# Moving two elementwise steps of a Mamba and mixture-of-experts layer off VectorE: marks to ScalarE, a first difference to GpSimd

### Which function is being tuned?

```python
h = _layernorm(x)
xz = h @ W_in.T;  x_inner, z = split(xz)
x_conv = silu(depthwise_causal_conv(x_inner, w_conv, b_conv))
delta, Bm, Cm = split(x_conv @ W_x.T, [256, 272])
delta = softplus(delta @ W_dt.T + b_dt)
state = exp(delta * A) * state + B * x_conv        # a scan over 256 steps, 16 states
y = (einsum(state, C) + x_conv * D) * silu(z)
x = x + _layernorm(y @ W_out.T)
h = _layernorm(x)
scores = softmax(h @ router_w.T + router_bias);  topk_scores, topk_idx = top_k(scores, 4)
out = sum_k topk_scores_k * expert[topk_idx_k](h) + shared_expert(h)
x = x + _layernorm(out)
```

### What was edited?

The marks of units 6 to 11, one VectorE comparison a unit (`is_equal`, L1689), become ScalarE work in the body of the same unit, u = b + 3: for each of 4 picks and 4 tiles one `Abs(pick - expert)` over 32 columns, and then `Relu(1 - that)` over all 512 columns into `picked`. Units 0 to 5 keep their form, a GpSimd subtraction and an Abs and a Relu of ScalarE. The first difference of units 1 to 8 moves from VectorE, where it read the projection in PSUM, to GpSimd, which reads an SBUF copy: `csb`, until now 32 partitions for the stored C part, is widened to all 96. TensorE's second half of the delta projection, which overwrites that PSUM bank, waits in those units for the copy and not for the difference. Units 0 and 9 to 15 keep the difference on VectorE.

```diff
@@ -201,7 +201,7 @@
             dtmp = msb("dtmp", [P, NH, UT])
             r1 = msb("r1", [96, UT])
             r2 = msb("r2", [96, UT])
-            csb = msb("csb", [2 * NS, UT])
+            csb = msb("csb", [96, UT])
             bcs = msb("bcs", [96, 2, UT], BF16)
             selb = msb("selb", [3 * 2 * NS, 2 * NS, P], BF16)
             bcv = msb("bcv", [P, NH])
@@ -396,6 +396,11 @@
                         stage_of(v)[:, n // TOPK, :], None).then_inc(scattered(v)[0], 16)
 
             NWD = 18
+
+            def rest_on_pool(f):
+
+                return 0 < f <= ROUTE_AT[0]
+
             XA, XB = 9 * TPU, TILES
 
             def slot_rows(dram, g):
@@ -763,7 +768,7 @@
                     if o == 0:
                         pe.wait_ge(s_sz[1], f + 1)
                     else:
-                        pe.wait_ge(s_r1, f + 1)
+                        pe.wait_ge(*((s_cev, f + 1) if rest_on_pool(f) else (s_r1, f + 1)))
                     for h in range(NH):
                         t = pe.matmul(PD[o][:], wdelta[:, h, o * P:(o + 1) * P], xc[:, f % 2, h, :],
                                       start=h == 0, stop=h == NH - 1)
@@ -1094,12 +1099,24 @@
                     act.activation(I8F[:, mine, :], i8s[:, :, 0:TOPK], ACT.Copy).then_inc(s_keep, 1)
 
                 def mark(b):
-                    if not has(b) or PART_OF[b] > 0:
-                        return
-                    act.wait_ge(s_away, b + 1)
-                    act.activation(away, away, ACT.Abs).then_inc(s_abs, 1)
+                    if not has(b) or PART_OF[b] == NPART - 1:
+                        return
+                    q = PART_OF[b]
+                    at = (b - PARTS[q][0]) * TPU
+                    if q == 0:
+                        act.wait_ge(s_away, b + 1)
+                        act.activation(away, away, ACT.Abs).then_inc(s_abs, 1)
+                    else:
+                        act.wait_ge(s_keep, 2 * (b + 1))
+                        act.wait_ge(s_oh, b)
+                        act.wait_ge(s_idx, q)
+                        for k in range(TOPK):
+                            for j in range(TPU):
+                                t = act.activation(away[:, k, :, j], ief[:], ACT.Abs, scale=-1.0,
+                                                   bias=I8F[:, b * TPU + j, k:k + 1])
+                        t.then_inc(s_abs, 1)
                     act.wait_ge(s_abs, b + 1)
-                    act.activation(picked[:, :, :, b * TPU:(b + 1) * TPU], away, ACT.Relu,
+                    act.activation(picked[:, :, :, at:at + TPU], away, ACT.Relu,
                                    scale=-1.0, bias=1.0).then_inc(s_oh, 1)
 
                 def x2_moments(b):
@@ -1229,7 +1246,8 @@
                     act.activation(bcs[:, f % 2, :], PA[0:96, :], ACT.Copy).then_inc(s_hi, 1)
                     if f > 0:
                         act.wait_ge(s_cst, 16 * f)
-                    act.activation(csb[:], PA[0:2 * NS, :], ACT.Copy).then_inc(s_cev, 1)
+                        act.wait_ge(s_r1, f)
+                    act.activation(csb[:], PA[0:96, :], ACT.Copy).then_inc(s_cev, 1)
 
                 def middle_parts(f):
                     if not has(f):
@@ -1465,6 +1483,15 @@
                     pool.wait_ge(s_rs, b + 1)
                     pool.tensor_tensor(nm[:], ng[:], rs[:], ALU.mult).then_inc(s_nm, 1)
 
+                def first_rest(f):
+                    if not has(f) or not rest_on_pool(f):
+                        return
+                    pool.wait_ge(s_hi, f + 1)
+                    pool.wait_ge(s_cev, f + 1)
+                    pool.wait_ge(s_mid, f)
+                    pool.wait_ge(s_bcs, f)
+                    pool.tensor_tensor(r1[:], csb[:], bcs[:, f % 2, :], ALU.subtract).then_inc(s_r1, 1)
+
                 def low_rest(f):
                     if not has(f):
                         return
@@ -1532,6 +1559,7 @@
                     times_c(u, 3)
                     bias_of_norm(nng, nrs, nnm, s_nng, s_nrs, s_nnm, u - 2)
                     scatter_some(u, 3)
+                    first_rest(u + 1)
                     times_c(u, 4)
                     softplus_sum(u + 1, 0)
                     scatter_some(u, 4)
@@ -1600,7 +1628,7 @@
                                       ALU.mult).then_inc(s_cl, 1)
 
                 def first_rest(f):
-                    if not has(f):
+                    if not has(f) or rest_on_pool(f):
                         return
                     dve.wait_ge(s_hi, f + 1)
                     dve.wait_ge(s_cev, f + 1)
@@ -1688,11 +1716,6 @@
                     dve.wait_ge(s_keep, 2 * (first + end))
                     return dve.tensor_tensor(picked[:, :, :, begin * TPU:end * TPU], experts_of((end - begin) * TPU),
                                              picks_of(first, begin, end), ALU.is_equal)
-
-                def mark_unit(b):
-                    if has(b) and 0 < PART_OF[b] < NPART - 1:
-                        q = PART_OF[b]
-                        mark(q, b - PARTS[q][0], b + 1 - PARTS[q][0]).then_inc(s_oh, 1)
 
                 def route_views(q):
 
@@ -1779,7 +1802,6 @@
                         x_mean(2 * TPU, XB, 4)
                     chunk(u, 4)
                     gate(u - 1, 1)
-                    mark_unit(u - 3)
                     for k in range(5, ROUTE_CHUNK):
                         chunk(u, k)
                     route(u)
```

### What does the profiler show before the change?

How to read it: one execution, slowest core, us unless ns; L and a number is a source line. 1 busy time by engine, 2 the same in 40 slices (tenths; PEclk the granted TensorE clock), 3 DMA queues, 4 the chain that set the end, 5 groups by cost and what they waited for, 6 DMA issues and landing times.

```text
span 1570.7 us, 20128 instructions
## 1 busy us (share of the span) xinstructions
PE 1398.1 (89%) x5560; PEld 807.8 (51%) x5560; DVE 1313.8 (84%) x1702; ACT 971.2 (62%) x2138; POOL 1170.0 (74%) x743
## 2 busy tenths in 40 slices
PE   5988999999999699888988968788999999999996
PEld 2334444444444244333433423257889889976664
DVE  7999999999999999999999999963743456556767
ACT  5658779779778476775875936556454444433455
POOL 1567677777777399998998958987677767777774
PEclk9999999999999899999999988999999999999998
DMA  6322433333333224242322212386767767742332
GB/s 206 108 79 110 142 102 128 124 120 119 115 133 112 84 93 154 93 166 73 120 88 102 93 64 90 105 307 177 216 192 206 197 191 200 199 110 79 108 100 86
DMA packets 172793, 207.80 MB, mean 132 GB/s; under 512 B 17682, under 2 KB 137234, under 8 KB 163730
## 3 DMA queue, kind: packets, MB, share of 16 engines
q1 hardware_dynamic: 154290, 169.28, 33.6%
q0 software_dynamic: 16384, 33.59, 7.2%
q10 hardware_dynamic: 2016, 3.67, 0.8%
HBM read 129.40 MB, written 77.07 MB: 131 GB/s over the span
## 4 chain that ended last, share of the span: by engine, by line
PE 39%; issue 19%; POOL 17%; DVE 15%; ACT 9%; SPq 1%; DVEq 0%; DMA 0%; ACTq 0%; POOLq 0%
POOL ARENA L1489 9%; DVE RB L1620 6%; POOL xs_scratch L394 6%; PE RB L1009 6%; PE Y L804 5%; PE RB L1033 4%; PE PAB L1009 4%; PE RB L984 3%; ACT ARENA L1271 3%; DVE ARENA L1626 3%; PE PAB L735 3%; PE Y L1022 2%; PE Y L998 2%; PE RB L968 2%; PE RB L970 2%
## 5 line engine op out<-in xcount | busy, mean ns | idle before, releaser
L1489 POOL TENSOR_TENSOR ARENA<-ARENA 128x2048 f32<-128x2048 f32 x127 | 575.8, 4533 | 155.9 <-DVE ARENA L1626 154.6
L1626 DVE TENSOR_TENSOR_SCAN ARENA<-ARENA,RB 128x1024 f32<-128x1024 f32 x256 | 585.4, 2287 | 10.7 <-DVE RB L1620 2.1
L804 PE MATMUL Y<-ARENA,idf 128*128 128x512 f32 x1024 | 492.8, 604 | 5.8 <-POOL ARENA L1489 5.4
L1271 ACT ACTIVATE ARENA<-dl,Aneg 128x510 f32<-128x510 f32 x512 | 336.4, 710 | 140.8 <-DVE ARENA L1626 139.7
L1567 POOL DMA_INDIRECT rows<-ys_scratch,IDX x256 | 244.5, 955 | 91.2 <-issue 81.6
L1620 DVE TENSOR_TENSOR RB<-xc,RB 128x1024 f32<-128x1024 f32 x256 | 309.9, 1211 | 0.1
L804 PEld LDWEIGHTS Y<-ARENA,idf 128*128 128x128 f32 x1024 | 194.2, 193 | 185.1 <-issue 146.9
L785 PE MATMUL RB<-bcs,selb 96*128 96x512 bf16 x512 | 157.7, 390 | 101.2 <-DVE ARENA L1626 93.7
L394 POOL DMA_INDIRECT xs_scratch<-stage,IDX x144 | 145.1, 1007 | 67.2 <-issue 34.6
L785 PEld LDWEIGHTS RB<-bcs,selb 96*128 96x128 bf16 x512 | 42.5, 99 | 263.2 <-DVE ARENA L1626 166.8
L394 POOL DMA_INDIRECT xs_scratch<-hsb,IDX x112 | 111.7, 997 | 37.7 <-issue 33.5
(11 more groups left out here) (187 smaller groups left out, 2080.6 us busy)
## 6 DMA issues: line engine op xcount, KB each, us to landing
ARENA<-c_scratch SPq DMA_DIRECT2D x64, 1024.0 KB, 4.7
xs_scratch<-zrow SPq DMA_DIRECT2D x88, 256.0 KB, 6.5
xg<-xs_scratch SPq DMA_DIRECT2D x88, 256.0 KB
ys_scratch<-yo SPq DMA_DIRECT2D x88, 256.0 KB
xn_scratch<-xn SPq DMA_DIRECT2D x16, 256.0 KB, 2.4
xn2T_scratch<-xn2T SPq DMA_DIRECT2D x16, 256.0 KB
ARENA<-in_gate_upT SPq DMA_DIRECT2D x4, 1024.0 KB, 10.3
rows<-ys_scratch,IDX POOLq DMA_INDIRECT x256, 2.5
```

The costliest lines, as they stand in the source:

```text
L804: t = pe.matmul(Y[h][:], idf[:], state[k % H_RING][:, i * UT:(i + 1) * UT], start=False, stop=p == NPAIR - 1 and i == NP2 - 1)
L1271: t = act.activation(a[:, i, :, 1:SEQ], dl[:, u % 2, h, :, 1:SEQ], ACT.Exp, scale=Aneg[:, h, n:n + 1])
L1489: pool.tensor_tensor(state_pair[p % (H_RING // NH)], state_pair[p % (H_RING // NH)], Cq[n % CQ_RING][:, at_c:at_c + CW].unsqueeze(1).to_br ...
L1626: dve.tensor_tensor_scan(state[k % H_RING], decay[k % A_RING], RB[k % 2][:], 0.0, ALU.mult, ALU.add).then_inc(s_scan, 1)
```

### How fast was the old version?

| | |
|---|---|
| time before, median of 3 runs | 1574.79 us (1574.57 to 1575.15) |
| profiled execution, its own time | 1572.66 us |
| span of the profiled execution | 1570.7 us |
| PE busy | 1398.1 us (89%) |
| DVE busy | 1313.8 us (84%) |
| POOL busy | 1170.0 us (74%) |
| ACT busy | 971.2 us (62%) |
| mean granted TensorE clock | 0.975 of full speed |

### What did the forecast say?

The prediction took VectorE as the bound in the scan. Moving the differences gives 4.8 us and moving the marks 12 + 7 = 19, together 24 us less: 1551 us, range 1545 to 1561.

### Did it help?

Run time went down by 1.1%.

The changed kernel took 1556.91 us (median of four runs, 1556.1 to 1557.96) beside 1574.68 us for the kernel before: a ratio of 0.989, 95% interval 0.9872 to 0.9907, or 17.8 us less.

What follows compares the result with a forecast made beforehand.

Steps and rivals of the forecast that it cites:

- The difference: Eight first differences leave VectorE for a gap on GpSimd, about 0.6 us each net of overlap, 4.8 us in all.
- GpSimd as the pace of the units with scatters: Units 9 to 14: GpSimd needs 61.1 us a unit, VectorE only 58.4; the gain is 6 x 2.0 = 12 us.
- VectorE's lead: On top of GpSimd's pace, VectorE runs ahead of it, eight states being buffered: 5 to 11 us more, 7 likely.
- Unit 14: Last of units 9 to 14, each to gain 2.0 us; its routing was to absorb GpSimd's lag.
- What a mark cost on VectorE: Six marks leave VectorE, about 4.65 us each, 27.9 in all, which can't all count.
- ScalarE, charged with nothing: 16 small operations and a Relu, 4 to 5 us a unit, ahead of a 6.0 us wait; charged nothing.

### Why was the prediction right in direction and in range, and where it was too large?

The prediction said 1551 us, in a range of 1545 to 1561; the kernel took 1556.91, down from 1574.68. Of 24 us forecast, 17.8 came.

**Main cause of the gain.** In the scan VectorE was busy 57.9 of 58.5 us in a plain unit and 62.5 of 63.1 in a unit with a mark, so what left it shortened the unit, up to what GpSimd allows. Eight units lost 0.59 us each by the moved difference (4.7 us), and units 9 to 13 lost 12.6 us by the moved marks. With the difference alone moved, units 0 to 7 were shorter by the same 0.59 us, and the kernel took 1569.93 us beside 1573.18.

**The difference, predicted at 4.8 us: right.** GpSimd needed 1.16 us for it and had 2.2 us of idle time in front of the next product; that product began up to 0.8 us after its scans, mostly 0.3, where it had been 0.1, and nothing waited for it.

**GpSimd as the pace of the units with scatters, predicted at 61.1 us a unit: right.** Units 10 to 13 took 61.1 us on average, and GpSimd never waited for a scan in them. With one of GpSimd's eight products a unit cut to a few columns (that pair left without its factor C), units 9 to 13 took 58.24 us each and the kernel 1542.61 us, 14.3 less. ScalarE's marks were the same there.

**VectorE's lead, predicted at about 7 us: wrong in size, under 3.** The prediction let VectorE run ahead of GpSimd by 5 to 11 us more than before, until the eight buffered states or the low part of the next projection (the third bf16 part, made from GpSimd's second difference) stopped it. GpSimd's lag at the end of a unit, from the end of the last scans to its product of them, grew from 3.8 us only to 6.6 in unit 9, and then stayed between 5.0 and 6.7. That is the 2.7 us that unit 9 gained over the later ones. The low part was not the cap: with its difference issued ahead of a product the kernel took 1556.14 us, and TensorE then stood waiting for GpSimd's products directly (8.8 us in the 240 us of units 10 to 13, where it had waited 8.9 for ScalarE). The cap that fits is TensorE's order: in its queue the first sum over pair p, which needs GpSimd's product, stands ahead of the broadcast that VectorE needs for chunk 2p + 6. The sum of one state and a broadcast in the changed kernel:

```profile
688.92 1.88 PE L809 MATMUL Y<-ARENA,idf 128*128 128x512 f32 x4
690.64 0.60 PE L790 MATMUL RB<-bcs,selb 96*128 96x512 bf16 x2
```

An estimate from these rows: four chunks of VectorE, 3.45 us each, lie between the scans of pair p and that broadcast's use. Of their 13.8 us the product takes 4.5, the sum 1.9 and the broadcast 0.6, which leaves a lag of 6.8 us; the largest seen was 6.9. The eight buffers alone would allow about 14 (six chunks, 20.7 us, less 4.5 and 1.9). No run changed that order, so it is worked out from the traces and not shown by an experiment. TensorE's granted clock was also 0.95 to 0.97 of full speed in units 10 to 13, against 1.00 with GpSimd relieved. But with the low part's difference issued early, unit 10 had a clock of 1.00 and still took 60.71 us with a lag of 6.9, so the cap doesn't need the lower clock.

**Unit 14, predicted at 2 us: almost nothing, 0.29.** The mark's 4.6 us left it, and the routing of the same unit gave them back. VectorE's comparison of 192 columns (two inputs in SBUF) took 5.32 us instead of 0.36, because GpSimd's product now fell on it. With that product held until the routing was done the comparison took 0.36 us, unit 14 was 4.6 us shorter and the kernel took 1551.59 us. A new wait of 1.67 us for TensorE's counts of the picks, with which the routing starts, less 2.63 us that a `tensor_scalar` no longer waited for the same product, makes up the rest within 0.3 us. The Trainium skill, SBUF — State Buffer, "Who interferes with whom", says that a VectorE instruction with two SBUF inputs contends with a GpSimd instruction that reads SBUF, and that whoever issues first holds the ports that the two share for the whole instruction. By that rule, as an estimate, 4.5 us of product could cost up to 4.5 us. The trace agrees in size: of the 5.32 us, 0.58 lie ahead of the product, while a scatter was being issued, and 4.51 are the product. It does not agree in order, for the comparison's recorded start is 0.58 us ahead of the product's, and yet the product was done first.

**What a mark cost on VectorE.** The prediction took 4.65 us as its duration (the six took 4.61 to 4.94) and didn't ask why 512 columns take that long. Its own work is 1.06 us, and the rest was GpSimd's product: the mark began inside the product and ended 0.93 us after it. Made twice, the second took 1.0 us. The saving of 4.65 us was still real, since VectorE was held for all of it.

**ScalarE, charged with nothing: right for this place only.** Its marks were put at 4 to 5 us a unit, with no row behind the figure, and took 4.15. VectorE waited 1.2 us a unit at the scan of chunk 8, where ScalarE's decays are due, and that went when GpSimd was relieved, so it wasn't the pace. With the marks issued behind the decays of chunks 8 and 9 VectorE waited 3.2 us a unit for ScalarE's evictions, and the kernel took 1558.58 us.

The terms add up: 4.7 + 12.6 + 0.3 + 0.1 (unit 8) = 17.7 us less scan, and the profile began the scan 1.4 us later, which gives the 16.3 us by which the scan ended earlier; the spans differ by 16.5. Against the forecast, the lead was 4.3 us too large and unit 14 1.7, which is 6.0 of the 6.2 us that it missed by.

### What carries over to other kernels?

When work leaves the bounding engine, ask at once which engine comes next and how many microseconds a stage it still has: here that gave 2.0 of 4.65 us a unit, and it was right. For the lead that a faster engine can build up, count the buffers and then the program order of the engines between the two: here the buffers would allow about 14 us of lag, by an estimate, and it never passed 6.9. And when an instruction takes several times what its shape takes elsewhere in the same trace, look at what the neighbouring engine does in that time, for the wait can move to another instruction once this one is gone, as it did in unit 14 for 5 us.

### What did the runs show of the hardware?

VectorE instructions with two SBUF inputs lasted until the end of a GpSimd product of SBUF tensors: 4.65 us instead of 1.06 for the mark, 5.32 instead of 0.36 for the comparison, although the comparison's recorded start was 0.58 us ahead of the product's. The `tensor_scalar` from f32 SBUF to int32, with one tensor input, did so too (up to 4.72 us instead of 0.23), while products and scans with one input in PSUM kept their 1.21 and 2.29 us beside the same products. In the other direction, the indirect DMA that GpSimd issued while the mark was under way took 1.63 to 1.66 us in all six units instead of 1.01. Sixteen ScalarE activations of 32 columns took 3.52 us, 0.22 each and 5.6 times the 0.63 us that one activation, a Relu, took over 512 columns.
